# Block by block first tiles, DMA transposes of keys and y, and a low rank product in four column groups

**Trace summary.** How to read it: one execution, slowest core, us unless ns; L and a number is a source line. 1 busy time by engine, 2 the same in 40 slices (tenths; PEclk the granted TensorE clock), 3 DMA queues, 4 the chain that set the end, 5 groups by cost and what they waited for, 6 DMA issues and landing times.

```text
span 1562.5 us, 23644 instructions; the slowest of 8 cores (1556.9 to 1562.5 us)
## 1 busy us (share of the span) xinstructions
PE 1469.0 (94%) x8848; PEld 836.8 (54%) x8848; DVE 788.7 (50%) x1336; ACT 632.8 (41%) x944; POOL 99.1 (6%) x103
## 2 busy tenths in 40 slices
PE   4979999999999999999999999999999999999995
PEld 1535556556556546546646646455555555555553
DVE  2343555555455455455455453455555555445553
ACT  1143553453453353353363361443343444444332
POOL 3001000000000000000000000000000000000000
PEclk9989999999999999999999999999999999999998
DMA  9953564311121120121121129932334332322001
GB/s 159 167 97 61 88 88 68 75 46 37 41 57 25 41 61 21 41 61 21 41 61 28 35 71 226 250 81 82 81 84 101 107 87 82 108 82 81 28 28 54
DMA packets 104658, 119.41 MB, mean 76 GB/s; under 512 B 69409, under 2 KB 85921, under 8 KB 102434
## 3 DMA queue, kind: packets, MB, share of 16 engines
q1 hardware_dynamic: 95346, 73.42, 18.3%
q0 software_dynamic: 9200, 44.47, 14.5%
HBM read 91.04 MB, written 44.04 MB: 86 GB/s over the span
## 4 chain that ended last, share of the span: by engine, by line
PE 82%; DVE 6%; ACT 5%; issue 4%; DMA 1%; POOL 0%; another core or an unknown queue 0%; ACTq 0%; DVEq 0%; POOLq 0%
PE PX L181 22%; PE PX L193 14%; PE PX L413 7%; PE PY L413 6%; DVE F L715 4%; PE PY L468 4%; PE PY L511 4%; PE PY L487 4%; PE PX L487 4%; PE PX L511 4%; PE PX L468 4%; PE PY L250 3%; PE PY L224 2%; ACT F L557 2%; DMA WV<-wv 1%
## 5 line engine op out<-in xcount | busy, mean ns | idle before, releaser
L181 PE MATMUL PX<-WV,XT 128*128 128x512 bf16 x1024 | 234.0, 383 | 5.7 <-DMA WV<-wv 5.7
L181 PE MATMUL PX<-WG,XT 128*128 128x512 bf16 x1024 | 233.1, 382 | 3.6 <-ACT SG L577 2.7
L709 DVE SCALAR_TENSOR_TENSOR SG<-PY,rms,SG 128x512 bf16<-128x512 f32 x128 | 89.7, 743 | 185.9 <-ACT rms L535 185.9
L181 PEld LDWEIGHTS PX<-WG,XT 128*128 128x128 bf16 x1024 | 100.6, 98 | 127.1 <-issue 8.2
L181 PEld LDWEIGHTS PX<-WV,XT 128*128 128x128 bf16 x1024 | 98.8, 98 | 119.4 <-issue 10.6
L724 DVE SCALAR_TENSOR_TENSOR S<-S,EAC,PY 128x512 f32<-128x512 f32 x120 | 84.3, 743 | 100.9 <-PE PY L250 100.9
L413 PE MATMUL PX<-WO,OT 128*128 128x512 bf16 x544 | 119.0, 379 | 0.0
L193 PE MATMUL PX<-XT,WK 128*128 128x256 bf16 x1024 | 114.6, 273 | 1.8 <-DMA WK<-wk 1.8
L577 ACT ACTIVATE SG<-PX 128x1024 bf16<-128x1024 f32 x64 | 65.4, 1024 | 124.7 <-PE PX L181 124.5
L529 ACT ACTIVATE SQJ<-PY 128x512 bf16<-128x512 f32 x128 | 75.2, 593 | 97.3 <-PE PY L228 96.3
L193 PE MATMUL PX<-XT,WQ 128*128 128x256 bf16 x1024 | 114.4, 273 | 0.0
(11 more groups left out here) (103 smaller groups left out, 2023.3 us busy)
## 6 DMA issues: line engine op xcount, KB each, us to landing
o_scr<-SG SPq DMA_DIRECT2D x64, 256.0 KB, 2.3
XB<-x SPq DMA_DIRECT2D x16, 1024.0 KB, 5.6
out<-W POOLq DMA_DIRECT2D x16, 1024.0 KB, 4.4
XT<-xt POOLq DMA_DIRECT2D x16, 512.0 KB, 6.2
WS<-wo SPq DMA_DIRECT2D x16, 512.0 KB, 5.1
WV<-wv POOLq DMA_DIRECT2D x4, 1024.0 KB, 28.2
WG<-wg POOLq DMA_DIRECT2D x4, 1024.0 KB, 76.5
wo_scr<-WSB SPq DMA_DIRECT2D x16, 256.0 KB, 3.9
```

Source lines behind the costliest of these rows:

```text
L181: mm = E.matmul(ps[:, ng * 512:(ng + 1) * 512], xt[:, kc * 256 + tb * 128:kc * 256 + tb * 128 + 128], w[:, blk * 4096 + kc * 512:blk * 409 ...
L709: E.scalar_tensor_tensor(g, ps[:, tb * 512:(tb + 1) * 512], rms[:, 2 * h + tb:2 * h + tb + 1], g, ALU.mult, ALU.mult).then_inc(s_og, 1)
```

**Timings so far.**

| what | us |
|---|---|
| median of 3 executions | 1566.15 (1565.08 to 1825.58) |
| the profiled execution, its time | 1563.98 |
| its span, slowest core | 1562.5 |
| TensorE busy | 1469.0 (94%) |
| VectorE busy | 788.7 (50%) |
| ScalarE busy | 632.8 (41%) |
| one attention tile (tile to tile) | 57.6 |
| one tile of the second layer | 35.5 |
| mean granted TensorE clock | 0.989 of full |

**Reference program.**

```python
q = heads(x @ Wq, DK) * scale                       # 4 heads, DK = 256
k = heads(x @ Wk, DK)
v = heads(x @ Wv, DV)                               # DV = 512
gk = heads(log_sigmoid(x @ gk_w1 @ gk_w2 + gk_b2) / 16, DK)   # gk_w1 is 1024 x 16
o = _gla_scan(q, k, v, gk)     # S = S * exp(g_t) + k_t v_t ; o_t = q_t S
g = x @ Wg
o = rms_norm(o) * g_norm_w * silu(g)
x = layernorm(x + o @ Wo)
xr = mu_r * x + (1 - mu_r) * x_prev                 # x_prev: x shifted by one row
xk = mu_k * x + (1 - mu_k) * x_prev
out = sigmoid(xr @ W_r.T) * (square(relu(xk @ W_k.T)) @ W_v.T)
x = layernorm(x + out)
```

**Change tried.**

- The first two tiles go block by block: as soon as one block of value weights has landed both tiles use it, and gate weights likewise. The logits of these tiles go to PY. Tile 1's gates, queries and keys are mixed with tile 0's state products and outputs. The second tile's x is loaded before the second value block.
- From tile 1 on, KD is transposed to KS by DMA, on the queue of SyncE, SBUF to SBUF; tile 0 keeps TensorE. The products of heads 2 and 3 move up, and wait for fewer drains.
- YB is transposed to YT by DMA as well; TensorE's transposes and ScalarE's copies to YT are gone, and the PSUM buffers of the second layer have fixed roles.
- The low rank product (16 columns) is widened to 32 with zeros and put to four groups of 32 output partitions, two of the eight contraction slices to each; the second product's weights stand four times, so that it sums the groups, and its bias rows come from constants that ScalarE adds.
- The gated rows SG have two buffers.

```diff
+            def block_major(ps, w, xt, blk):
+
+                for tb in range(2):
+                    for kc in range(8):
+                        mm = E.matmul(ps[:, tb * 512:(tb + 1) * 512],
                                       xt[:, kc * 256 + tb * 128:kc * 256 + tb * 128 + 128],
                                       w[:, blk * 4096 + kc * 512:blk * 4096 + kc * 512 + 512],
                                       start=(kc == 0), stop=(kc == 7))
...
             def low_rank(j):
                 xt = XT[j % 2]
                 E.wait_ge(s_xt[j % 2], 16 * (j // 2 + 1))
+
                 for kc in range(8):
-                    mm = E.matmul(py(j, "gk")[0:16, 0:256], gw1[:, kc * 16:(kc + 1) * 16],
-                                  xt[:, kc * 256:(kc + 1) * 256], start=(kc == 0), stop=(kc == 7))
+                    g = 32 * (kc % 4)
+                    mm = E.matmul(py(j, "gk")[g:g + 32, 0:256], gw1[:, kc * 32:(kc + 1) * 32],
+                                  xt[:, kc * 256:(kc + 1) * 256], start=(kc < 4), stop=(kc >= 4))
                 mm.then_inc(s_z1, 1)
...
+            E.wait_ge(s_xt[0], 16)
+            E.wait_ge(s_wv[0], 16)
+            v_block(0, 0)
+            E.wait_ge(s_xt[1], 16)
+            v_block(1, 0)
             E.wait_ge(s_gw, 32)
             E.wait_ge(s_init, 2)
             low_rank(0)
-            v_unit(0, 0, True)
+            E.wait_ge(s_wv[1], 16)
+            v_block(0, 1)
             E.wait_ge(s_z1b, 1)
-            gate_logits(0)
...
+            gate_logits(py(0, "Z0"), 0)
...
+            v_block(1, 3)
+            E.wait_ge(s_vd, 4)
+            q_unit(0, 0)
...
+            E.wait_ge(s_pm, 1)
+            low_rank(1)
             E.wait_ge(s_cst, 32)
-            E.wait_ge(s_pm, 1)
-            key_transposes(0, 0, 0)
+            E.wait_ge(s_wg[0], 16)
+            E.wait_ge(s_ke, 1)
+            g_block(0, 0)
+            E.wait_ge(s_z1b, 2)
             E.wait_ge(s_pm, 2)
-            key_transposes(0, 0, 1)
-            state(0, 0, 0)
-            E.wait_ge(s_ktc, 2)
-            state(0, 0, 1)
+            gate_logits(py(1, "Z0"), 0)
+            gate_logits(py(1, "Z1"), 1)
+            E.wait_ge(s_ke, 2)
+            g_block(1, 0)
+            E.wait_ge(s_ez, 3)
+            key_transposes(0)
+            E.wait_ge(s_ez, 4)
+            key_transposes(1)
+            E.wait_ge(s_wg[1], 16)
+            E.wait_ge(s_sg, 1)
+            g_block(0, 1)
+            state(1, 0, 0)
+            E.wait_ge(s_sg, 2)
+            g_block(1, 1)
+            state(1, 0, 1)
+            E.wait_ge(s_sg, 3)
+            q_unit(1, 0)
             E.wait_ge(s_su, 2)
-            state(0, 0, 2)
+            state(1, 0, 2)
+            E.wait_ge(s_sg, 4)
+            q_unit(1, 1)
             E.wait_ge(s_su, 4)
-            state(0, 0, 3)
-            for n in range(4):
-                if n < 2:
-                    E.wait_ge(s_ke, n + 1)
-                else:
-                    E.wait_ge(s_sg, n - 1)
-                g_unit(0, n)
...
             E.wait_ge(s_su, 6)
-            low_rank(1)
+            chunk_out(1, 0, 0)
...
                 scores(j, s, 0)
-                E.wait_ge(s_ke, 2 * j - 1)
-                v_unit(j, 0, False)
+                if j == 2:
+                    E.wait_ge(s_sg, 7)
+                else:
+                    E.wait_ge(s_ke, 2 * j - 1)
+                v_unit(j, 0)
                 E.wait_ge(s_z1b, j + 1)
-                E.wait_ge(s_ke, 2 * j)
-                gate_logits(0)
+                if j == 2:
+                    E.wait_ge(s_sg, 8)
+                else:
+                    E.wait_ge(s_ke, 2 * j)
+                gate_logits(PX[1], 0)
                 scores(j, s, 1)
+                chunk_out(j, s, 0)
                 E.wait_ge(s_vd, 2 * j + 1)
-                gate_logits(1)
-                chunk_out(j, s, 0)
+                gate_logits(PX[0], 1)
                 E.wait_ge(s_ez, 2 * j + 1)
-                v_unit(j, 1, False)
+                v_unit(j, 1)
                 E.wait_ge(s_pm, 2 * s + 2)
                 chunk_out(j, s, 1)
+                E.wait_ge(s_ez, 2 * j + 2)
+                v_unit(j, 2)
                 E.wait_ge(s_og, 8 * s + 2)
-                key_transposes(j, s, 0)
-                E.wait_ge(s_ez, 2 * j + 2)
-                v_unit(j, 2, False)
+                chunk_out(j, s, 2)
+                E.wait_ge(s_va, 2 * j + 1)
+                v_unit(j, 3)
                 E.wait_ge(s_og, 8 * s + 4)
-                chunk_out(j, s, 2)
-                E.wait_ge(s_ktc, 2 * s + 1)
-                key_transposes(j, s, 1)
-                E.wait_ge(s_va, 2 * j + 1)
-                v_unit(j, 3, False)
-                E.wait_ge(s_og, 8 * s + 6)
                 chunk_out(j, s, 3)
...
-                if i + 1 < NT:
-                    for tb in range(2):
-                        E.wait_ge(s_si, 2 * i + tb + 1)
-                        y_transposes(i + 1, tb, PR[(n + 4 + tb) % 4])
                 if i + 2 < NT:
                     E.wait_ge(s_ot[i % 2], 16 * (i // 2 + 2))
                     for tb in range(2):
-                        E.wait_ge(s_rk, 2 * i + tb + 1)
-                        out_proj(i + 2, tb, PR[(n + 6 + tb) % 4])
+                        E.wait_ge(s_si, 2 * i + tb + 1)
+                        out_proj(i + 2, tb, PR[tb])
+                if i == 0:
...
             def low_rank_copy(j):
                 E.wait_ge(s_z1, j + 1)
                 wait(E, s_z, 2 * j)
-                E.copy(z1b[0:16, :], py(j, "gk")[0:16, 0:256]).then_inc(s_z1b, 1)
-
...
-            def y_copies(i, n0):
-                yt = YT[i % 2][:, :].rearrange("p (k t) -> p k t", k=8)
-                for tb in range(2):
-                    E.wait_ge(s_yt, 2 * i + tb + 1)
-                    if tb == 0:
-                        wait(E, s_xk, i - 1)
-                        wait(E, s_cy, i)
-                    E.copy(yt[:, :, 2 + tb * 128:130 + tb * 128],
-                           PR[(n0 + tb) % 4][:, :].rearrange("p (k t) -> p k t", k=8)).then_inc(s_yc, 1)
...
+            def load_v(b):
+                E.dma_start(out=WV[:, b * 4096:(b + 1) * 4096], in_=wv_d[b, :, :]).then_inc(s_wv[b], 16)
+
+            load_xt(0)
+            load_v(0)
+            load_xt(1)
             E.dma_start(out=gw1[:, :], in_=gw1_d[:, :]).then_inc(s_gw, 16)
-            load_xt(0)
             E.dma_start(out=gw2[:, :], in_=gw2_d[:, :]).then_inc(s_gw, 16)
-            for b in range(4):
-                E.dma_start(out=WV[:, b * 4096:(b + 1) * 4096], in_=wv_d[b, :, :]).then_inc(s_wv[b], 16)
-                if b == 1:
-                    load_xt(1)
...
+                if 0 < j < NT - 1:
+                    E.wait_ge(s_st, 4 * j)
+                    for hp in range(2):
+                        E.wait_ge(s_kd, 2 * j + hp + 1)
+                        E.dma_start_transpose(out=KS[:, hp * 1024:(hp + 1) * 1024].rearrange("p (k t) -> p k t", k=8),
+                                              in_=KD[:, hp * 1024:(hp + 1) * 1024]).then_inc(s_kst[hp], 16)
...
+            def transpose_y(i):
+                wait(E, s_xk, i - 1)
+                wait(E, s_cy, i)
+                for tb in range(2):
+                    E.wait_ge(s_yb, 2 * i + tb + 1)
+                    E.dma_start_transpose(out=YT[i % 2][:, :].rearrange("p (k t) -> p k t", k=8)[:, :, 16 + tb * 128:144 + tb * 128],
+                                          in_=YB[:, tb * 1024:(tb + 1) * 1024]).then_inc(s_yt[i % 2], 16)
+
+            for i in range(NT):
+                if i + 2 < NT:
+                    load_o(i + 2)
+                    load_x(i + 2)
+                transpose_y(i)
...
     gw2 = np.zeros((128, 1024), dtype=f32)
-    gw2[0:16] = inputs["L0_attn_gk_w2"]
+    gw1 = np.zeros((8, 128, 32), dtype=f32)
+    gw1[:, :, 16:32] = inputs["L0_attn_gk_w1"].reshape(8, 128, 16)
+    for g in range(4):
+        gw2[32 * g + 16:32 * g + 32] = inputs["L0_attn_gk_w2"]
...
```

More of the change, by code:

```diff
@@ L173, in tensor_program, with tok_major @@
         def tensor_program(E):
-            def tok_major(ps, w, sw, xt, tb, half, first):
+            def tok_major(ps, w, xt, tb, half):
                 for ng in range(2):
                     blk = half * 2 + ng
-                    if first:
-                        E.wait_ge(sw[blk], 16)
                     for kc in range(8):
                         mm = E.matmul(ps[:, ng * 512:(ng + 1) * 512],
+                                      xt[:, kc * 256 + tb * 128:kc * 256 + tb * 128 + 128],
+                                      w[:, blk * 4096 + kc * 512:blk * 4096 + kc * 512 + 512],
+                                      start=(kc == 0), stop=(kc == 7))
+                return mm
+            def block_major(ps, w, xt, blk):
+                for tb in range(2):
+                    for kc in range(8):
+                        mm = E.matmul(ps[:, tb * 512:(tb + 1) * 512],
```

(191 more changed lines are left out.)

198 lines of the change are left out of this document (93 added, 105 removed).

**Effect.** Change in run time: -3.7%.

| | before | after |
|---|---|---|
| median of 4 runs, us | 1565.85 | 1507.33 (1505.1 to 1509.25) |
| ratio to before | | 0.9627, 95% interval 0.9608 to 0.9646 |
| span of the slowest core, us | 1562.5 | 1504.9 |
| TensorE busy, us | 1469.0 | 1415.7 |
| ScalarE busy, us | 632.8 | 586.1 |

The kernel became 3.7% faster, 58.5 us. The forecast was 1500 us, 1484 to 1522.

The account below looks back on a forecast made before the run. TensorE was taken to bound the kernel almost everywhere. Attention tiles 38, low rank product 6, start 16, second layer 12, change of layers minus 6 sum to 66 us: 1566 to about 1500 us, range 1484 to 1522.

Parts of the forecast that it names:

- The waits in a tile: Attention tiles 2 to 15: 1.48 us wait before the third head vanishes, 0.38 us before the second logits is covered.
- Key transposes, 0.88 us a tile: Attention tiles 2 to 15: sixteen key transposes leave TensorE, 0.44 us a group of eight, 0.88 us a tile.
- Low rank product, 0.4 us a tile: Low rank product of 0.98 us: four column groups might overlap; 0.4 us off, times 15, 6 us.
- The start, 16 us: Before tile 2: it begins at about 129 us instead of 145.94, loads binding until key weights land; gain 16 us.
- The change of layers, minus 6 us: Between the layers: the first y's DMA transposes queue behind the weight loads, a loss of 6 us.
- The second layer, 12 us: Second layer: sixteen transposes, 0.88 us, leave each 35.5 us tile, fourteen times, 12 us.
- The strongest way to the other side: Transposes on one DMA queue land late, 3 us a tile over thirty tiles, about 1590 us; slower by over 2%: 0.04.

**Why the prediction was right in its total, and which steps missed.**

The measured 1507.33 us lies in the range of 1484 to 1522 and within 8 us of the 1500 forecast. The total is right in part because two misses cancelled: 13 attention tiles gave 49.9 us where 41 were forecast, 9 us more, and the start and the change of layers together gave 18 us less than forecast (traces of the slowest cores).

**The main cause.** The kernel is faster mainly because an attention tile takes 53.8 instead of 57.6 us: 13 of these tiles gave 49.9 of the 57.6 us by which the slowest core's span became shorter. Of the 3.84 us a tile, 0.88 are the key transposes, 0.63 the low rank product, and the other 2.3 the waits, of which the wait before the third head's product was 1.64 and that before the second logits 0.54.

What removed the largest of these, the wait before the third head, was the order of TensorE's products. They take the two PSUM buffers PY in turn. Before, the first key transposes stood between the products of the second and the third head (heads 1 and 2, counted from 0), so the third got the buffer of head 1, and VectorE gates head 1 only after its scan of the decays (VectorE's timeline of the kernel before, in the same tile):

```profile
908.53 4.77 DVE L715 TENSOR_TENSOR_SCAN F<-F 128x256 f32<-128x256 f32 x8 [0.39 <-ACT F L557]
913.21 1.38 DVE L709 SCALAR_TENSOR_TENSOR SG<-PY,rms,SG 128x512 bf16<-128x512 f32 x2
```

The third head's product started at 914.96, right behind it. After, no key transposes stand there, the third head gets the buffer of head 0, and waits for nothing.

With this one wait put back, and all else of the change kept, the kernel took as long as before: ratio 0.9998 against 0.9627, 58 us more. TensorE had 2.7 us of wait per tile again. It reached the wait 16.0 us into the tile instead of 17.6, because products ahead of it were gone, but its third head's product began at 18.7 us, nearly where it began before (19.2). In nearly all tiles TensorE then ran the next 3 us at a granted clock of 0.50 (1.2 GHz), which cost 1.4 us more; the one tile of that core whose clock stayed at 1.00 took 56.8 us, the others about 58.2. So the equality with the time before is a coincidence of a longer wait, a lower clock and fewer products; what the run shows is that the gain in the attention tiles depends on this wait being gone. That the total includes the clock also means that the 58 us are not the worth of the 1.64 us wait alone.

**The waits in a tile.** The forecast was that both, 1.48 us before the third head and 0.38 us before the second gate logits, would vanish. They did. The step was undersized: by the starts of the products the gaps are 1.64 us (909.87 + 3.45 to 914.96) and 0.54 us (901.86 + 0.11 to 902.51), 0.32 us more in all than the idle entries, which begin only at the modelled end of the product before. With the second logits put back ahead of the first head's product the tile took 0.43 us more. The reason given, that the third head's product waits only for head 0, was right: putting back its wait for head 1 brought the wait back. What the forecast lacked is that the wait would have grown, and the clock fallen, had only products been removed.

**Key transposes, 0.88 us a tile.** Right. The forecast took sixteen transposes, 0.44 us a group of eight, off each tile. With them back on TensorE behind the heads the tile took 54.72 instead of 53.84 us and the kernel 12.4 us more. The waits did not return with them.

**Low rank product, 0.4 us a tile.** Undersized. In four column groups it went from 0.98 to 0.34 us; with it back in one group of 16 columns the tile took 0.63 us more. The forecast of 0.4 us had left room for weight loads setting the pace; they did not.

**The start, 16 us.** The forecast had tile 2 begin at about 129 us instead of 145.94, with weight loads setting the time up to tile 0's keys, some 51 us of products behind them and a few short waits. This step failed. In the slowest cores tile 2's first product came 10.0 us earlier (135.98), and its scores only 6.7 us (145.97 to 139.25, medians of the cores). Four things were missed. The second key block of weights came at 71.6 us instead of 69.6 (medians); that is in part how the weights landed in this run, as other runs with the same start had it at about 70, and their scores of tile 2 at 136.2 to 137.7 us, which is still short of the forecast. The first gate block was waited for until 80.9 us, and its products took 4.6 instead of 3.45 us at a granted clock of 0.70. Tile 2's x was not there until 135.98 us. And ScalarE, which alternates norms and SiLU at the end of tile 1, loads its tables six times between 121 and 139 us, so that the last head was drained only at 140.5 us, while the last product of tile 1 had ended near 134; the value unit behind this wait took 4.9 instead of 3.45 us at a granted clock of 0.70. With the last norm ahead of the last SiLU the wait before tile 2's scores fell from 5.1 to 2.3 us (medians) and the kernel took 5.8 us less, give or take 4, which shows this part. The other three are read from the trace and not tested, and how much the block order is worth by itself was not tried.

**The change of layers, minus 6 us.** The forecast was a loss of 6 us, as the first tile's y would queue behind the weight loads. Right in kind, too small: 12.4 us were lost. The wait for the shifted mixture XR, ahead of the second layer's first product, grew from 2.0 to 17.7 us, while 3.3 us of other work there went, TensorE's y transposes among it. The y of the first tile was ready near 930 us, but its transposes were issued at 939.4 us, behind a transpose of 1 MB that held SyncE's queue for 14.8 us. With the y transposes issued first, the wait for XR fell from 17.7 to 7.7 us and the kernel took 10.8 us less. So what y queued behind was one transpose. The same kind of transpose held the queue for 4.5 us at 945 us and for 6.0 us at the median; that it took 14.8 us because the weight loads ran beside it is likely (the DMA engines moved 344 to 372 GB/s from 920 to 930 us) but was not tested. Of the 7.7 us that stay, VectorE was busy for most: an addition of 1.2 us that came first, 1.3 us of waiting for the transposes, then 1.2 and 3.3 us for the shift, with nothing for TensorE beside them.

**The second layer, 12 us.** The forecast took TensorE's sixteen transposes of y, 0.88 us, off each tile. Right: 35.5 to 34.6 us a tile, 11.7 us over the tiles and 1.3 us at the end. The y transposes land in 6.1 us, and from the second tile on TensorE waits for none of them.

**The strongest way to the other side**, transposes by DMA that land late in the steady tiles and cost 3 us a tile, did not come: those of the keys land in 5.0 us, and no state product waits. That the second buffer of the gated rows SG matters was neither forecast nor tried alone.

**What to carry to other kernels.**

Before taking work off a busy engine, find the wait that it would reach earlier: if what ends that wait is a chain on another engine, move the wait as well, or the time comes back, and with it perhaps a spell at the lower clock: here 1.5 us of products fewer ahead of the wait gave a wait that was 1.1 us longer, and 1.4 us of lower clock. Price a gap by the starts of the products around it, not by the idle entry. When a transfer joins a queue, read what stands ahead of it at the one moment that has no slack, the first tile of a stage, and put the short urgent one first; another queue for it is no easy way out, as the Trainium skill ("DMA: Bandwidth & Descriptors", Rules for kernel authors) wants transposes from different queues serialized, which no run here tried.

**What the hardware showed that was not expected.**

- A wait of 2.56 us in the attention tiles was followed by about 3 us at a granted clock of 0.50, and cost 4.3 us a tile in all; in one tile of the same core a wait of 2.52 us was followed by a granted clock of 1.00, and the tile was 1.4 us shorter than the others. The wait of 1.48 us before the change was followed by products at the full rate.
- Four column groups of 32 outputs ran eight products of 256 columns in 0.34 us, where one group of 16 needed 0.98 us; the steps into and out of the group were 0.20 us in both kernels.
- The same DMA transpose of head outputs held SyncE's queue for 4.5 us when the DMA engines moved 214 GB/s (945 to 950 us) and for 14.8 us when it began beside the weight loads and they moved 344 to 372 GB/s; two transposes of y (256 KB each) held it for 5.1 to 5.4 us there.
